# Attention with grouped heads: the V product as split fp32r products for two query tiles, and a new order of items

**Profiler page.** The page is one execution under the profiler, slowest core; times in us unless marked ns, Lnnn a source line. Parts: engine busy times, 40 slices in busy tenths (PEclk is TensorE's granted clock), DMA queues, the critical chain, the costliest instruction groups (busy, mean ns, idle before and its releaser), DMA issues. The chain is left out here.

```text
span 3296.5 us, 50055 instructions
## 1 busy us (share of the span) xinstructions
PE 2782.7 (84%) x16112; PEld 2206.1 (67%) x16112; DVE 2200.8 (67%) x3777; ACT 1649.5 (50%) x3284; POOL 1356.7 (41%) x1263
## 2 busy tenths in 40 slices
PE   6988998999889719991479999999999972888898
PEld 5666766666667519991358888888888851555598
DVE  5666556566665327664579999999999968333354
ACT  4434444344343204440357877777777741334443
POOL 3545556556464230003126666666666642000100
PEclk9999999999999859995689999999999985999899
DMA  4000000000000132322322333333333221222222
GB/s 145 1 7 6 17 8 1 22 7 1 13 1 1 50 127 97 113 69 62 98 72 98 122 113 107 117 116 104 120 110 110 94 87 38 64 65 71 82 102 90
DMA packets 168553, 224.63 MB, mean 68 GB/s; under 512 B 12384, under 2 KB 137312, under 8 KB 163424
## 3 DMA queue, kind: packets, MB, share of 16 engines
q1 hardware_dynamic: 165216, 213.02, 19.5%
q0 software_dynamic: 3072, 8.39, 0.8%
HBM read 178.38 MB, written 42.99 MB: 67 GB/s over the span
## 5 line engine op out<-in xcount | busy, mean ns | idle before, releaser
L759 POOL TENSOR_TENSOR attn_probs<-attn_probs,attn_rinv 128x1024 f32<-128x1024 f32 (+6 forms) x256 | 355.7, 1396 | 312.7 <-DVE attn_rinv L609 303.5
L687 ACT ACTIVATE attn_probs<-attn_score,attn_nmax 128x1024 f32<-128x1024 f32 (+6 forms) x256 | 213.7, 835 | 242.0 <-DVE attn_nmax L604 235.6
L502 PE MATMUL attn_score<-attn_kT,attn_qT 128*128 128x512 f32 (+3 forms) x1248 | 309.7, 377 | 15.8 <-ACT attn_probs L687 15.4
L483 PE MATMUL attn_bank<-attn_pT,attn_V 128*128 128x512 f32 (+3 forms) x832 | 318.2, 534 | 0.9 <-ACT attn_pT L564 0.9
L751 POOL TENSOR_TENSOR attn_rs<-attn_raw,attn_in_rope 64x512 f32<-64x512 f32 x160 | 238.9, 1493 | 191.2 <-ACT attn_raw L664 184.9
L1826 ACT ACTIVATE ssm_decay<-ssm_decay,ssm_tab 128x128 f32<-128x128 f32 x1024 | 312.2, 392 | 0.0
L512 PE MATMUL attn_tbank<-main_ident,attn_probs 128*128 128x128 f32 x1376 | 206.5, 284 | 85.1 <-DVE attn_pT L562 67.7
L483 PEld LDWEIGHTS attn_bank<-attn_pT,attn_V 128*128 128x128 f32 x832 | 159.8, 196 | 151.8 <-issue 131.2
L502 PEld LDWEIGHTS attn_score<-attn_kT,attn_qT 128*128 128x128 f32 x1248 | 217.9, 191 | 54.2 <-issue 10.5
L1743 PE MATMUL ssm_ybank<-ssm_wout,ssm_yg 128*128 128x256 f32 x1024 | 245.5, 383 | 2.5 <-issue 2.5
L512 PEld LDWEIGHTS attn_tbank<-main_ident,attn_probs 128*128 128x128 f32 x1376 | 161.5, 145 | 124.0 <-issue 52.7
(11 more groups left out here) (283 smaller groups left out, 6214.1 us busy)
## 6 DMA issues: line engine op xcount, KB each, us to landing
ssm_decay<-sums_rows SPq DMA_DIRECT2D x128, 512.0 KB, 3.7
ssm_eacb<-decay_rows SPq DMA_DIRECT2D x224, 128.0 KB, 3.1
ffn_w_in<-moe_w_dram SPq DMA_DIRECT2D x16, 1024.0 KB, 6.1
logit_rows<-soft_logits SPq DMA_DIRECT2D x32, 512.0 KB, 3.2
comb_logits<-logit_rows SPq DMA_DIRECT2D x16, 1024.0 KB, 4.8
moe_in<-disp_zeros SPq DMA_DIRECT2D x4, 1280.0 KB, 8.5
ffn_rows<-moe_in SPq DMA_DIRECT2D x8, 640.0 KB, 7.1
moe_out<-ffn_result SPq DMA_DIRECT2D x8, 640.0 KB, 6.4
```

What stands on the lines that cost most here:

```text
L483: last = nc.tensor.matmul(out[:, q0:], V[b][:, j, :], pT[c][:, j, q0:], start=(j == 0), stop=(j == nb - 1))
L502: last = nc.tensor.matmul(score[u % 2][:, c0:c1], qp[:, i * P:(i + 1) * P], kp[:, c0:c1], start=(n == 0), stop=(n == 2))
L687: nc.scalar.activation(probs[u % NP][:, 0:keys_of(i)], score[u % 2][:, 0:keys_of(i)], ACT.Exp, bias=nmax[:, u % NP:u % NP + 1], scale=1.0, ...
L759: nc.gpsimd.tensor_tensor(row, row, rinv[:, u % NP:u % NP + 1].broadcast_to([P, keys_of(i)]), ALU.mult)\
```

**Timings so far.**

| | us |
|---|---|
| time, median of 3 runs (lowest, highest) | 3288.65 (3286.99, 3299.08) |
| the profiled execution: its time, its span | 3298.29, 3296.5 |
| TensorE busy, whole span | 2782.7 (84%) |
| VectorE busy | 2200.8 (67%) |
| ScalarE busy | 1649.5 (50%) |
| GpSimd busy | 1356.7 (41%) |
| V product on TensorE (L483) | 318.2 |
| scores on TensorE (L502) | 309.7 |
| transposes on TensorE (L512) | 206.5 |

**Task.**

```python
x = x + attn(_layernorm(x))                # the layer that the diff touches
q = (x @ Wq.T).reshape(b, s, 16, 128)      # k, v: 4 heads of 128
q = q * cos + _rotate_half(q) * sin        # k likewise
scores = jnp.einsum('bhqd,bhkd->bhqk', q, k) * scale
mask = iq >= ik - 128                      # a query sees all keys up to 128 past it
attn = jax.nn.softmax(jnp.where(mask, scores, -inf), axis=-1)
out = jnp.einsum('bhqk,bhkd->bhqd', attn, v)
return out.reshape(b, s, 16 * 128) @ Wo.T
```

**Change tried.** The probabilities' transposes are split: ScalarE copies each half from PSUM as rounded fp32r, VectorE subtracts that from PSUM for the rest part; V is split the same way once in a round. The V product becomes three fp32r products, for two query tiles instead of four, so four items per head instead of two. The items' units are chosen anew, and the four output products stand in different units. VectorE takes the next unit's maximum ahead of the reciprocal, and multiplies by the cosines a unit later than before. The first projections of a round come in the order k, q, k, q. V is loaded into a buffer that held the weights of the V projection.

```diff
@@ -260,6 +260,8 @@
 GT = BANK // P
 NG = QT // GT
 QKCOLS = (HG + 1) * DH
+PT = 2
+NPG = QT // PT
 
 
 def attention_stage(nc, x_sb, xT, ident, loaded, wqk_d, wo_d, values_d):
@@ -288,26 +290,26 @@
         return sum(1 for v, _, _ in halves if v <= u) if u >= 0 else halves_through(u + NU) - NHALF
 
 
-    first_items = [(kind, 1, 0, c) for kind in "kq" for c in range(NG)]
-    last_items = [("o", -1, HG - 1, 1)] + [("w", -1, 0, c) for c in range(QT // 2)]
+    first_items = [("k", 1, 0, 0), ("q", 1, 0, 0), ("k", 1, 0, 1), ("q", 1, 0, 1)]
+    last_items = [("o", -1, HG - 1, 2), ("w", -1, 0, 1), ("o", -1, HG - 1, 3), ("w", -1, 0, 2), ("w", -1, 0, 3)]
 
     def projected(u):
         h, i = units[u]
         if h == HG - 1:
-            return first_items[i - 1:i] if i >= 1 else []
-        at_ = (1, GT + 1) if h == 0 else (2, 4)
+            return dict(zip((1, 3, 4, 5), ([x] for x in first_items))).get(i, [])
+        at_ = {0: (4, 7), HG - 2: (3, 5)}.get(h, (3, 7))
         return [("q", 0, h + 1, at_.index(i))] if i in at_ else []
 
     def multiplied(u):
         h, i = units[u]
-        found = []
-        if i == LAG:
-            found += [("o", 0, h - 1, 1)] if h else last_items[:1]
-        if h == 0 and i in (LAG + 1, LAG + 2):
-            found += last_items[1:3] if i == LAG + 1 else last_items[3:]
-        if i == GT + LAG:
-            found.append(("o", 0, h, 0))
-        return found
+        own = {4: [("o", 0, h, 0)], 6: [("o", 0, h, 1)]}
+        if h:
+            own.update({0: [("o", 0, h - 1, 2)], 2: [("o", 0, h - 1, 3)]})
+        else:
+            own.update({0: last_items[0:1], 1: last_items[1:2], 2: last_items[2:3], 3: last_items[3:4], 5: last_items[4:5]})
+        if h == HG - 1:
+            own[7] = [("w", 0, 0, 0)]
+        return own.get(i, [])
 
     items = [x for u in range(NU) for x in projected(u) + multiplied(u)]
     NI = len(items)
...
-        V = [mem.sb(f"V{i}", [P, QT, DH]) for i in range(2)]
+        V_in = wv_in[:, :, :].rearrange("p k n -> p (k n)").rearrange("p (j d) -> p j d", d=DH)
+        V = [mem.sb(f"V{part}", [P, QT, DH], F32R) for part in range(2)]
-        pT = [mem.sb(f"pT{g}", [P, QT, BANK]) for g in range(NG)]
+        pT = [[mem.sb(f"pT{g}{part}", [P, QT, PT * P], F32R) for part in range(2)] for g in range(2)]
...
@@ -473,17 +479,16 @@
                         for n, (wp, xp) in enumerate(pairs):
                             last = nc.tensor.matmul(out[:, :], wp, xp, start=(n == 0), stop=(n == len(pairs) - 1))
                     elif kind == "o":
-                        through = halves_through(h * QT + c * GT + GT - 1)
-                        wait(pe, half_copied[0], owner * (NHALF // 2) + (through + 1) // 2)
-                        wait(pe, half_copied[1], owner * (NHALF // 2) + through // 2)
-                        wait(pe, v_in[b], (owner - b) * (16 // B) + 16)
-                        nb = keys_of(c * GT + GT - 1) // P
+                        wait(pe, half_split, owner * NHALF + halves_through(h * QT + c * PT + PT - 1))
+                        wait(pe, v_split, owner + 1)
+                        nb = keys_of(c * PT + PT - 1) // P
                         for j in range(nb):
-                            q0 = max(0, j - WIN // P - c * GT) * P
-                            last = nc.tensor.matmul(out[:, q0:], V[b][:, j, :], pT[c][:, j, q0:],
-                                                    start=(j == 0), stop=(j == nb - 1))
+                            q0 = max(0, j - WIN // P - c * PT) * P
+                            for n, (vp, pp) in enumerate(split_products((V, pT[c % 2]))):
+                                last = nc.tensor.matmul(out[:, q0:PT * P], vp[:, j, :], pp[:, j, q0:],
+                                                        start=(j == 0 and n == 0), stop=(j == nb - 1 and n == 2))
                     else:
-                        wait(pe, o_copied, owner * NO + NO)
+                        wait(pe, o_copied, owner * NO + (HG - 1) * NPG + c + 1)
                         wait(pe, wo_in, (owner - b) * (16 // B))
                         for j in range(2):
                             t0 = (2 * c + j) * P
@@ -494,7 +499,9 @@
 
                 def scores(it, b, u):
                     h, i = units[u]
-                    wait(pe, rope_done, rope_number(it, "q", h, i // GT) + 1)
+                    k_number = rope_number(it, "k", 0, (keys_of(i) - 1) // BANK)
+                    q_number = rope_number(it, "q", h, i // GT)
+                    wait(pe, rope_done, (q_number if h or i // GT else k_number if i + 1 >= GT else q_number) + 1)
                     wait(pe, exp_done, it * NU + u - 1)
                     for c0 in range(0, keys_of(i), BANK):
                         c1 = min(c0 + BANK, keys_of(i))
@@ -507,7 +514,7 @@
                     wait(pe, probs_done, it * NU + u + 1)
                     for q, (v, j0, j1) in enumerate(halves):
                         if v == u:
-                            wait(pe, half_copied[q % 2], it * (NHALF // 2) + q // 2)
+                            wait(pe, half_split, it * NHALF + q - 1)
                             for j in range(j0, j1):
                                 last = nc.tensor.transpose(tbank[q % 2][:, (j - j0) * P:(j - j0 + 1) * P],
                                                            probs[u % NP][:, j * P:(j + 1) * P], ident[:, :])
@@ -544,27 +551,25 @@
                 for x in last_items:
                     item(ROUNDS, 0, x)
 
-            def copy_halves(eng, it, u, which):
-
+            def transposed_half(q):
+                u, j0, j1 = halves[q]
                 h, i = units[u]
-                g = i // GT
-                for q, (v, j0, j1) in enumerate(halves):
-                    if v == u and q % 2 == which:
-                        wait(eng, half_done, it * NHALF + q + 1)
-
-                        if h > 0:
-                            wait(eng, item_done, place_of_product(it, h - 1, g) + 1)
-                        elif not (isinstance(it, int) and it == 0):
-                            wait(eng, item_done, place_of_product(it - 1, HG - 1, g) + 1)
-                        dst = pT[g][:, j0:j1, (i % GT) * P:(i % GT + 1) * P]
-                        src = tbank[which][:, 0:(j1 - j0) * P].rearrange("p (j c) -> p j c", c=P)
-                        if which == 0:
-                            nc.vector.tensor_copy(dst, src).then_inc(half_copied[0], 1)
-                        else:
-                            nc.scalar.activation(dst, src, ACT.Copy).then_inc(half_copied[1], 1)
+                dst = [part[:, j0:j1, (i % PT) * P:(i % PT + 1) * P] for part in pT[i // PT % 2]]
+                return dst, tbank[q % 2][:, 0:(j1 - j0) * P].rearrange("p (j c) -> p j c", c=P)
 
             @block.vector
             def _(dve):
+                def rest_halves(it, u):
+                    for q, (v, j0, j1) in enumerate(halves):
+                        if v == u:
+                            (hi, lo), src = transposed_half(q)
+                            wait(dve, half_rounded, it * NHALF + q + 1)
+                            nc.vector.tensor_tensor(lo, src, hi, ALU.subtract).then_inc(half_split, 1)
+
+                def rest_values(it):
+                    wait(dve, v_rounded, it + 1)
+                    nc.vector.tensor_tensor(V[1][:, :, :], V_in[:, :, :], V[0][:, :, :], ALU.subtract).then_inc(v_split, 1)
+
                 def times_cos(it, x):
                     kind, d, h, c = x
                     r = rope_number(it + d, kind, h, c)
@@ -611,29 +616,31 @@
                 def add_output(it, b, x):
                     if not_there(it, x):
                         return
-                    c, owner = x[3], it - 1
+                    c, owner = x[3], it + x[1]
+                    b = b if x[1] == 0 else 1 - b
                     wait(dve, item_done, place(it, x) + 1)
                     wait(dve, x_added, (owner - 1) * NW + c + 1)
-                    rows = x_sb[:, (1 - b) * QT + 2 * c:(1 - b) * QT + 2 * c + 2, :]
+                    rows = x_sb[:, b * QT + 2 * c:b * QT + 2 * c + 2, :]
                     nc.vector.tensor_tensor(rows, rows, bank[parity(it, x)][:, :].rearrange("p (j d) -> p j d", j=2),
                                             ALU.add).then_inc(x_added, 1)
 
                 def one_round(it, b):
                     for u in range(NU):
                         after, before = unit_after(it, b, u), unit_before(it, b, u)
-                        invert(it, u)
                         if after:
                             row_max(*after)
+                        invert(it, u)
                         if before:
-                            copy_halves(dve, before[0], before[2], 0)
+                            rest_halves(before[0], before[2])
                         for x in ropes(it, u - 2):
                             rest_turned(it, b, x)
                         for x in ropes(it, u - 1):
```

(68 more changed lines are left out.)

**Forecast.** The prediction took TensorE to set the pace in the attention loop. It summed 27 (V product) + 30 (idle time) - 10 (V's split) = 47 us, from 3288.65 to about 3242 us, range 3185 to 3295.

**After the run.** Change in run time: +0.86%.

The changed kernel took 3320.7 us in the median (3310.96 to 3322.88) beside 3293.13 us for the kernel before: a ratio of 1.0086, 95% interval 1.0068 to 1.0103. It is slower, by about 28 us.

The account below looks back on a forecast made before the run.

Parts of the forecast that it names:

- TensorE sets the pace: Attention loop, 400 to 800 us: TensorE busy 362.6 of 400 us, VectorE 243.5, ScalarE 176.4.
- about 98 us of idle time in the attention: TensorE idle 37 us in the 400 to 800 us stretch, 31 ahead of the transposes; about 98 us in the loop.
- 30 of them by evener units and by the maximum ahead of the reciprocal: Attention loop: smaller items in more tiles and the maximum ahead of the reciprocal even out the tiles, 30 us back.
- VectorE goes to some 295 of 380 us: Attention stretch: 160 subtractions for 80 copies of 0.587 us add about 50 us to VectorE, nearly the pace, but not it.
- The V product saves 27 us as three fp32r products: V product on TensorE: 318.2 us as fp32 becomes 291 us as three fp32r products, 27 us less, on the path.
- V's own split costs about 10 us of waiting: Once in eight rounds, V's split may make the first product wait, 1 to 2 us each, about 10 us.
- The strongest way to slower: Transpose banks freed later, adding 0.3 us to each of 256 tiles: about 3340 us; slower by over 0.5% had chance 0.16.

**Why the prediction was wrong.**

The forecast was 3242 us, 47 us faster; the kernel took 3320.7 us, 0.86% slower.

**The main cause** is VectorE's new order of work. Its rotation instructions read two operands from SBUF. With GpSimd idle at their start they take 0.68 to 0.69 us; when they begin while a GpSimd instruction is at work, they end 0.55 us after it does (185 of 188 cases in the changed kernel). The product with the cosines took 0.69 us in each of 80 cases before, all begun with GpSimd idle, and 1.42 us in the mean in the 76 of 80 cases that now begin under a GpSimd instruction. The order moved the rotation under GpSimd's work in two ways: the cosines stand a unit later, and the reciprocal stands behind the maximum, which lets the normalization start late and run on into the rotation. The rotation went from 226 to 302 us on an engine that the split had also loaded, and TensorE's transposes waited for it. With the old order put back, and the split, its copies and the new spread of items kept, the rotation took 227 us and the kernel 3271.8 us, 0.74% faster than before: the order alone turned a gain of 22 us into a loss of 28. With the new order kept and GpSimd's normalization only cut into pieces of 256 columns, the rotation took 235 us and the kernel 3284.1 us, 0.35% faster than before, though GpSimd's work grew. That is the test of the mechanism, as only the length of GpSimd's instructions was changed. The product with the cosines stayed at 1.25 us there, as most of them begin under the products with the sines, which weren't cut. The split's load on VectorE adds to the loss: with each subtraction done for half of its columns, which leaves work out, the changed kernel took 3301.3 us, 19 less.

The Trainium skill's page "SBUF — State Buffer", section "Who interferes with whom", states this rule: a VectorE instruction with two inputs in SBUF contends with a GpSimd instruction that reads SBUF, the port pair that the two engines share is an exclusive lock, the order of issue decides which of the two waits, and a VectorE instruction with at most one SBUF input doesn't contend outside the 2-port modes. The traces agree: 0.69 us for the products with the cosines that came first, 1.42 for those that came second, and the subtractions of the transposed halves, with one operand in PSUM, took 0.61 us in the mean when GpSimd was idle at their start and 0.57 when it wasn't.

Point by point:

- *TensorE sets the pace, and about 98 us of idle time in the attention are to be won, 30 of them by evener units and by the maximum ahead of the reciprocal.* This step failed. The maximum's place was taken for a help; with the reciprocal alone put back ahead, the changed kernel took 3300.6 us, 20 less. TensorE's idle time from 100 to 1100 us rose from 98 to 141 us, and even with the old order it was 107: the split and the new spread of items together won none of it back.
- *VectorE goes to some 295 of 380 us, nearly the pace but not it.* The share came out, 313 of 400 us, but in a stretch with fewer tiles in it (95 normalizations for 97), and "not it" failed: TensorE's waits ahead of the transposes, 43 of these 400 us, were all for VectorE. The sum counted the subtractions, and those came as priced (0.589 us in the mean). It left out that the moved instructions could change their own length: the cosines' new place had no price in it at all.
- *The V product saves 27 us as three fp32r products.* The direction was right; its own row measured 318.2 to 301.6 us, 17 saved. The term was mis-sized: 291 us for 2208 products is 0.132 us each, and they took 0.137. All of TensorE's busy time up to the next stage fell from 996 to 968 us, and its idle time rose from 128 to 173: the loss is waiting, not work.
- *V's own split costs about 10 us of waiting.* TensorE waited 1.3 us for it in the whole attention.
- *The strongest way to slower was the longer path from transpose through ScalarE to VectorE, freeing the banks late, at about 3340 us.* The place of the wait was right: TensorE's matmuls waited 112 us for VectorE's subtraction, where they had waited 68 for VectorE's copy and 12 for ScalarE's. The longer path and the load of the subtractions are the smaller part of that: with the old order put back both stay as the change has them, the wait is 89 us, and the kernel is faster than before the change. The other 23 us come with what stood ahead of the subtraction in VectorE's list.

The cosines' move isn't slow by itself: in the kernel before it left the time as it was (ratio 1.0009, 0.9998 to 1.0019), while VectorE's 90 us of waiting ahead of these products went to nothing. With the split on VectorE as well it costs time.

Two things stay open. The state-space stage, whose code is the same, took 1058 to 1063 us in every kernel with the split and 1055 in both without. The changed kernel's trace shows two places there where TensorE waits 2.29 and 2.63 us, in place of 1.00 and 1.49, for nothing that the profile names, each followed by 3.4 us at a granted clock of 0.5 (1.2 GHz); why wasn't tried. And no run took the new spread of items alone, so the 22 us that the split and the spread are worth together aren't divided. The trace with the old order put back shows only that they lie in work and not in waits: up to the next stage TensorE was busy 964 us and idle 135, where it was busy 996 and idle 128 in the kernel before.

**What to carry to other kernels.**

Before an instruction with two SBUF operands is moved on VectorE, look up which GpSimd instruction runs at its new place, and compare its shortest and longest durations in the trace: a group that reads 691/693/695 ns has a place that is worth keeping. An order of work that looks idle (VectorE waiting 90 us for the projection's copy) can be what keeps two engines apart. Where they can't be kept apart, shorter GpSimd instructions let VectorE in sooner, at the price of more GpSimd time (362 to 477 us here).

**What the runs showed of the hardware.**

The same 128x512 operation on two SBUF operands on VectorE took from 0.68 to 2.42 us, by what GpSimd was doing when it began. GpSimd pays too when it comes second: of each two 64x512 products with the sines, the first, begun in the kernel before just behind VectorE's cosines, took 1.72 us in the mean and the second 1.26; in the changed kernel, where the cosines came later, they took 1.34 and 1.33. Cutting the normalization into pieces of 256 columns raised it from 362 to 477 us on GpSimd and made the whole kernel 37 us shorter.
